# A softmax normalise moved between engines inside a software-pipelined transformer block

### Which function is being tuned?

```python
def _fq(x, delta, zp, n_bits):
    xi = _round_ste(x / delta) + zp
    xq = jnp.clip(xi, 0.0, 2.0 ** n_bits - 1.0)
    return (xq - zp) * delta
...
def _attn(x, ctx, wq, wk, wv, wo, bo, dq, dk, dv, dw):
    ...
    sim = jnp.einsum('bhid,bhjd->bhij', _fq(q, dq, 128.0, 8), _fq(k, dk, 128.0, 8)) * SCALE
    attn = jax.nn.softmax(sim, axis=-1)
    out = jnp.einsum('bhij,bhjd->bhid', _fq(attn, dw, 0.0, 8), _fq(v, dv, 128.0, 8))
    out = out.transpose(0, 2, 1, 3).reshape(b, n, D)
    return out @ wo + bo
h1 = _ln(x, ln1_g, ln1_b)
x = _attn(h1, h1, ...) + x          # 16 heads of 16 features
h2 = _ln(x, ln2_g, ln2_b)
x = _attn(h2, context, ...) + x
h3 = _ln(x, ln3_g, ln3_b)
hg = h3 @ ff_w1 + ff_b1
a, g = jnp.split(hg, 2, axis=-1)
x = a * jax.nn.gelu(g, approximate=False) @ ff_w2 + ff_b2 + x
```

### What was edited?

Three edits. The normalise of step 1 goes from eight POOL instructions to one DVE instruction over all eight heads, right behind the reciprocal of that half. The reciprocal for the half of step 2 is taken within step 2, ahead of the DVE job `v2`, and not at the start of step 3's work. On ACT the rows of the second layer norm (`h2`) come after the exponentials of step 3, where they came after the jobs of step 2. The semaphore of the normalise is split in two, one for each parity, since two engines now add to it.

```diff
--- before.py
+++ after.py
@@ -64,8 +64,9 @@
     [("up", 7), ("v1", 0), ("wo2", 0)],
     [("v1", 1), ("wo2", 1), ("down", 0)],
 ]
-SUM_BEFORE = {8: "ln1T", 14: "v1", 15: "v1"}
+SUM_BEFORE = {2: "v2", 8: "ln1T", 14: "v1", 15: "v1"}
 SCORES_LAST = (8, 12, 14)
+DVE_NORM = (1,)
 FIRST_FULL = 3
 NL = 3
 SLOT = {job: n for n, job in enumerate(job for step in JOBS for job in step)}
@@ -234,7 +235,8 @@
         emptied = [sem(f"emptied{b}") for b in range(NL)]
         scores_done = sem("scores_done"); pv_done = sem("pv_done")
         max_done = sem("max_done"); shift_done = sem("shift_done"); exp_done = sem("exp_done")
-        total_done = sem("total_done"); inv_done = sem("inv_done"); norm_done = sem("norm_done")
+        total_done = sem("total_done"); inv_done = sem("inv_done")
+        norm_done = [sem(f"norm_done{r}") for r in range(2)]
         pt_in = [sem(f"pt_in{r}") for r in range(2)]; o_done = sem("o_done")
         hi_done = {k: sem(f"{k}_hi") for k in ("ctxT", "ln1T", "ln2T", "ln3T")}
         bn_done = [sem(f"bn_done{s}") for s in (1, 2, 3)]
@@ -368,7 +370,7 @@
             def turn(it, t):
                 n, r = it.duo(t), t % 2
 
-                sp.wait_ge(norm_done, n + 1)
+                sp.wait_ge(norm_done[r], unit(it, t) + 1)
                 sp.sem_inc(sp_waited, 1)
                 wait(sp, pv_done, n - 1)
                 sp.sem_inc(sp_waited, 1)
@@ -624,7 +626,7 @@
                 if q == 0:
                     act.wait_ge(shift_done, n + 1)
 
-                    wait(act, norm_done, n - 1)
+                    wait(act, norm_done[r], unit(it, t))
                 for h in range(4 * q, 4 * q + 4):
                     kw = {"accum_out": total[:, r, h:h + 1]} if q >= 2 - ACT_SUMS[t] else {}
                     last = act.activation(ex[:, r, h * P:(h + 1) * P], S[:, 2 * r + q, (h % 4) * P:(h % 4 + 1) * P],
@@ -668,7 +670,7 @@
 
             def layer_norms(it, t):
                 i = it.i
-                if t == 2 and it.has(-1):
+                if t == 3 and it.has(-1):
                     ln_norm(1, h2, xa, i - 1)
                 if t == 5 and it.has(-2):
                     ln_norm(2, h3, x2, i - 2)
@@ -689,11 +691,11 @@
                     b, bt = it.back(t - 3)
                     if bt % 2 and b.has_duo(bt):
                         o_out(b, bt)
-                    if t == 5:
+                    if t in (3, 5):
                         layer_norms(it, t)
                     for j in jobs[early:]:
                         job(it, *j)
-                    if t != 5:
+                    if t not in (3, 5):
                         layer_norms(it, t)
 
             run(act, body)
@@ -823,8 +825,21 @@
                 if ACT_SUMS[t] < 2:
                     dve.wait_ge(total_done, total_count(it, t))
 
-                wait(dve, norm_done, n - 1)
+                wait(dve, norm_done[r], unit(it, t))
                 dve.reciprocal(inv_total[:, r, :], total[:, r, :]).then_inc(inv_done, 1)
+
+            def normalise(it, t):
+
+                n, r, att = it.duo(t), t % 2, t // 8
+                dve.wait_ge(inv_done, n + 1)
+
+                wait(dve, pt_in[r], unit(it, t) * 16)
+                dve.sem_inc(dve_waited, 1)
+                low = pn[:, r, :].bitcast(U8).rearrange("p (h k b) -> p h k b", k=P, b=2)
+                dve.scalar_tensor_tensor(out=low[:, :, :, 0], in0=heads(ex[:, r, :]),
+                                         scalar=inv_delta[:, 4 * att + 3:4 * att + 4],
+                                         in1=inv_total[:, r, :].unsqueeze(2).to_broadcast([P, 8, P]),
+                                         op0=ALU.mult, op1=ALU.mult).then_inc(norm_done[r], 1)
 
             def sums_within(it, t):
 
@@ -961,6 +976,8 @@
                     if b1.has_duo(t1) and not sums_within(b1, t1):
                         row_sum(b1, t1)
                         sum_inverse(b1, t1)
+                        if t1 in DVE_NORM:
+                            normalise(b1, t1)
                     layer_norms(b1, t1)
                     for j in b1.step_jobs(t1):
                         if late(b1, t1, *j):
@@ -1012,7 +1029,7 @@
                     last = pool.tensor_scalar(low[:, h, :, 0], ex[:, r, h * P:(h + 1) * P],
                                               inv_total[:, r, h:h + 1], inv_delta[:, 4 * att + 3:4 * att + 4],
                                               ALU.mult, ALU.mult)
-                last.then_inc(norm_done, 1)
+                last.then_inc(norm_done[r], 1)
 
             def ln_rstd(it, st, g):
 
@@ -1035,7 +1052,7 @@
                 i = it.i
                 for t in range(STEPS):
                     b1, t1 = it.back(t - 1)
-                    if b1.has_duo(t1):
+                    if b1.has_duo(t1) and t1 not in DVE_NORM:
                         normalise(b1, t1)
                     if t == 1 and it.has(-1):
                         ln_rstd(it, 1, i - 1)
```

### What does the profiler show before the change?

One profiled execution on the slowest core, in us unless ns is written; L12 is line 12 of the kernel. 1 busy time (PEld: TensorE's weight loads), 2 busy tenths in 40 slices (PEclk: granted clock), 3 DMA queues, 4 the chain that ended last, 5 costly groups with the idle time before them and its releaser, 6 DMA issues.

```text
span 2835.6 us, 65961 instructions
## 1 busy us (share of the span) xinstructions
PE 2591.5 (91%) x16476; PEld 1938.8 (68%) x16476; DVE 2168.7 (76%) x4384; ACT 2201.1 (78%) x8062; POOL 2280.8 (80%) x4582
## 2 busy tenths in 40 slices
PE   5669999999999999999999999999999999999888
PEld 4447767776776677677677767767676676767666
DVE  5787787888777878777778778788877787878752
ACT  3578888888888787888888888888888878788751
POOL 3698888888888888888888888888888888888841
PEclk8689999999999999999999999999999999999999
DMA  4243333334333333333333333333433333333311
GB/s 132 64 90 80 82 80 80 79 86 90 75 80 88 79 83 82 80 81 82 82 83 83 83 81 80 82 78 86 90 75 81 87 79 83 82 82 79 66 37 26
DMA packets 622483, 226.66 MB, mean 80 GB/s; under 512 B 548816, under 2 KB 617808, under 8 KB 621904
## 3 DMA queue, kind: packets, MB, share of 16 engines
q1 hardware_dynamic: 616880, 223.43, 35.5%
q10 hardware_dynamic: 5280, 0.41, 0.2%
HBM read 55.99 MB, written 16.78 MB: 26 GB/s over the span
## 4 chain that ended last, share of the span: by engine, by line
POOL 30%; PE 26%; ACT 17%; issue 15%; DVE 9%; DMA 2%; DVEq 0%; POOLq 0%; ACTq 0%; SPq 0%
POOL pn L1012 26%; PE L L464 17%; ACT ex L630 11%; PE L L485 4%; POOL rstd L1026 2%; PE L L456 2%; DVE total L819 2%; DMA pt<-pn 2%; PE O L561 2%; PE S L545 1%; DVE bn L928 1%; ACT hq_hi L645 1%; ACT L630 1%; ACT gelu L658 1%; DVE hq_lo L857 1%
## 5 line engine op out<-in xcount | busy, mean ns | idle before, releaser
L1012 POOL TENSOR_SCALAR pn<-ex,inv_total,inv_delta 128x128 uint8<-128x128 f32 x4096 | 1888.7, 483 | 416.4 <-DVE inv_total L827 398.5
L630 ACT ACTIVATE ex<-S,shift 128x128 f32<-128x128 f32 x4096 | 1306.3, 386 | 339.7 <-POOL pn L1012 318.2
L795 DVE TENSOR_REDUCE negmax<-S 128x8 f32<-128x1024 f32 x512 | 621.1, 1213 | 212.0 <-PE S L545 205.5
L630 ACT ACTIVATION_READ_ACCUMULATOR ex<-S,shift 128x1 f32 x2432 | 562.5, 231 | 46.1 <-issue 46.1
L485 PE MATMUL L<-w,y 128*128 128x256 f32 x2048 | 485.9, 392 | 3.4 <-DVE xb L902 1.7
L464 PE MATMUL L<-hf_hi,w_hi 128*128 128x512 f32 x1024 | 437.5, 427 | 12.9 <-ACT gelu L658 12.0
L485 PEld LDWEIGHTS L<-w,y 128*128 128x128 f32 x2048 | 397.3, 199 | 62.1 <-DVE xb L902 3.1
L464 PE MATMUL L<-hf_lo,w_hi 128*128 128x512 f32 x1024 | 404.9, 395 | 0.0
L464 PE MATMUL L<-hf_hi,w_lo 128*128 128x512 f32 x1024 | 404.4, 395 | 0.0
L819 DVE TENSOR_REDUCE total<-ex 128x4 f32<-128x512 f32 (+1 forms) x352 | 272.3, 774 | 84.2 <-ACT ex L630 83.9
L561 PE MATMUL O<-pt,vp 128*32 128x128 f16 x4096 | 215.0, 225 | 99.4 <-DMA pt<-pn 98.3
(11 more groups left out here) (106 smaller groups left out, 4165.0 us busy)
## 6 DMA issues: line engine op xcount, KB each, us to landing
xin<-in_x SPq DMA_DIRECT2D x32, 512.0 KB, 3.8
xw<-in_x SPq DMA_DIRECT2D x32, 512.0 KB, 4.0
xr<-xw SPq DMA_DIRECT2D x32, 512.0 KB, 2.9
xin<-in_ctx SPq DMA_DIRECT2D x32, 512.0 KB, 3.7
out<-xb SPq DMA_DIRECT2D x64, 256.0 KB, 2.2
pt<-pn SPq DMA_TRANSPOSE x512, 3.0
y<-in_ff_w SPq DMA_DIRECT2D x2, 1024.0 KB, 5.9
w<-in_ff_w SPq DMA_DIRECT2D x1, 1024.0 KB, 10.0
```

Of the source, the lines that this page charges most:

```text
L630: last = act.activation(ex[:, r, h * P:(h + 1) * P], S[:, 2 * r + q, (h % 4) * P:(h % 4 + 1) * P], ACT.Exp, bias=shift[:, r, h:h + 1], sca ...
L795: dve.tensor_reduce(negmax[:, r, :], heads(S[:, 2 * r:2 * r + 2, :].rearrange("p a n -> p (a n)")), AX.X, ALU.max, negate=True).then_inc(m ...
L1012: last = pool.tensor_scalar(low[:, h, :, 0], ex[:, r, h * P:(h + 1) * P], inv_total[:, r, h:h + 1], inv_delta[:, 4 * att + 3:4 * att + 4], ...
```

### How fast was the old version?

| | us |
|---|---|
| median of 3 runs | 2835.14 (2833.16 to 2838.43) |
| profiled execution, its own time | 2837.38 |
| span of that profile | 2835.6 |
| PE busy | 2591.5 (91%) |
| POOL busy | 2280.8 (80%) |
| ACT busy | 2201.1 (78%) |
| DVE busy | 2168.7 (76%) |
| POOL, normalise `pn` (L1012), x4096 | 1888.7, 483 ns each |
| ACT, exponentials (L630), x4096 | 1306.3, 386 ns each |

### Did it help?

About level: a run takes 0.47% more time than it did.

The changed kernel is slower: 2851.14 us median against 2837.84 us for the kernel before, run beside it, seven runs of each, a ratio of 1.0047 (95% interval 1.0036 to 1.0057). A later comparison gave 2843.34 against 2834.91 us, 1.0031 (1.0020 to 1.0043).

What follows compares the result with a forecast made beforehand. POOL was taken to set the pace, with VectorE, once given the normalise, setting when POOL may start. About 0.3 us in each of 32 passes, 10 to 12 us in all, gave 2823 us, range 2798 to 2843 us.

Steps and rivals of the forecast that it cites:

- That VectorE would hold most of the gain back: Steps 1 to 3: most of the 3.9 us taken from POOL would not reach the end, as VectorE then sets POOL's start.
- The normalise was put at 1.25 us on VectorE: Step 1's moved normalise, 1024 elements a row: estimated at 1.25 us from a 740 ns operation and a 1.23 us reduction.
- VectorE's idle stretches of 0.25 and 0.78 us: Steps 2 and 3, waits for TensorE: they swallow 1.03 us, leaving VectorE 0 to 0.3 us later than before.
- The reciprocal of step 3: On VectorE: was at 1457.69, forecast to stay at 1457.7 to 1458.0.
- The start of POOL's work on step 3: About 0.5 us after step 3's reciprocal, at 1458.2 to 1458.5; before, it came shortly before 1458.64.
- The failed step: POOL's earlier start on step 3's half gains about 0.3 us in each of 32 passes, 10 to 12 us in all.
- TensorE's gap should nearly close: TensorE's 2.26 us wait for the transposed half of step 1 nearly goes, but its 72 us is not the gain.
- The later second layer norm costs nothing: Moving the second layer norm's rows later is free, since its transposes were held up by the same TensorE gap.
- The way named to the other side: Normalise takes 2 us or delays the exponentials; VectorE 0.5 us late each pass, about 2850 us; slower by over 0.2%: 0.21.

### Why was the prediction wrong?

The prediction was 2823 us, between 2798 and 2843 us, and faster; measured was 2851.14 us, slower by 0.47% (ratio 1.0036 to 1.0057).

**The main cause.** TensorE's clock. The change closes TensorE's wait of 2.28 us in step 3, but the time is not won: in every pass TensorE now gets to the scores of step 8 early and stands there 1.5 to 1.6 us for a cast on VectorE. Behind that idle time the granted clock fell from 2.4 to 1.2 GHz in the gate products (the first products of the feed-forward part, in step 7) in 11 of 24 passes of one trace and 10 of another. A pass behind such a fall took 85.06 us, one without 84.00 us. With 2.2 us of useless products put where TensorE waited, in the passes of the rolled loop alone, all falls in the 24 passes went, a pass took 83.86 us, and the kernel took 2830.94 us, against 2843.34 us for the changed kernel and 2834.91 us for the kernel before, run beside it. The same filling made the kernel before slower, 2872.96 us, so it is not the extra products that gain. The Trainium skill ("TensorE: Matmul & The Clock Gate", "What's actually happening") says that the clock gate is set "based on how busy the PE has been recently"; the 1.62 us of idle time ahead of the falls, and their absence when it was filled, agree, though 13 of the 24 waits had no fall behind them.

**Why the kernel before did not suffer from it.** There the clock fell earlier, in step 3 or 4, at the end of the 2.28 us of waiting or just behind it, in 16 of 24 passes. In exactly these TensorE, slowed, did not stand before step 8. In the 8 others it stood there 1.59 to 1.77 us, and none was followed by a fall in step 7. So the change took away the early falls and let the later wait stand in 24 of 24 passes in place of 8, and it is behind this wait that a fall costs 1.06 us.

**That VectorE would hold most of the gain back was right.** The normalise was put at 1.25 us on VectorE and took 1.29 us, with 0.24 us of waiting for its own reciprocal. VectorE's idle stretches of 0.25 and 0.78 us swallowed most of it, as said, and POOL (GpSimd), relieved of 3.9 us a pass, waited 1.82 and 1.05 us for the next two reciprocals. The reciprocal of step 3 came 0.44 us later than before, counted from the start of the pass, where 0 to 0.3 us had been forecast.

**The start of POOL's work on step 3 came at the late end of the forecast.** It was to lie between 1458.2 and 1458.5 us, in the time of the pass read before the change. Set to that pass, it came at 1458.4 in the mean of the passes without a fall. But before the change this work began at 1458.5, so the window meant a gain of 0 to 0.3 us, and the forecast took its upper end. Measured, the work on step 3 began 0.11 us earlier and that on step 4 0.12 us (59.02 against 59.13 and 67.08 against 67.20 us behind the start of the pass).

**The failed step: "The gain is thus about 0.3 us in each of 32 passes, 10 to 12 us in all".** Two things are wrong with it. First, of the 0.3 us only 0.18 us arrived (84.18 to 84.00 us), about 6 us over 32 passes (and 32 times 0.3 us is 9.6 us, a little under the sum given). Even that is not shown to come from POOL's earlier start: with useless products in TensorE's gap and no change on VectorE, the kernel before had passes of 83.88 us, about as short as those of the changed kernel with no fall. Second, and this turned the sign, the sum had no term for the clock. The prediction said that TensorE's gap should nearly close and then dropped it, since POOL set the pace; it did not ask where TensorE would stand instead. In the profiled execution the term is 10 passes x 1.06 us = 10.6 us, more than the 24 x 0.18 = 4.3 us that the rest brought; the sum, +6.3 us in these passes, is what was measured. The median of the changed kernel there is 8 us above the profiled execution, which would be some 8 more such passes. None of the other executions was traced; their mean granted clock was 0.968 to 0.972 of full speed against 0.972 in the profiled one, lowest in the two slowest, which points the same way.

**The fall of the clock in the kernel before was overlooked too.** Filling the gap of step 3 there with 3.9 us of products took the falls away, and a pass was 83.88 us instead of 84.18 us, but its first and last passes were 7.1 us longer, and the kernel took 2837.12 us against 2831.11 us for the kernel before, run beside it. Passes with a fall in step 3 or 4 took 84.15 us and those without 84.23 us, so no cost of such a fall can be seen. The change traded it for a rarer one that cost 1.06 us when it came, since the gate products are what ScalarE's gelu waits for: it waited 69.7 us for them over the run, against 60.8 us before.

**"The later second layer norm costs nothing" held in one comparison.** With these rows put back the kernel took 2846.01 us where the changed kernel took 2843.34 us, run beside it. But in another set it took 2832.56 us, with the kernel before at 2831.11 us and the changed kernel not run, so the question is not closed. Without the moved normalise it does not seem to hold: with that back on GpSimd, the rows left late and the reciprocal of step 2 left early, the kernel took 2870.30 us against 2831.11 us before; the two were not tried apart.

**The way named to the other side had the time but not the mechanism.** VectorE 0.5 us late in each pass was to give about 2850 us. The normalise did not take 2 us, the passes without a fall were not longer than before, and with the normalise still on VectorE the kernel with the filled wait took 2830.94 us.

**What stays open.** The same idle time of 1.6 us stood in every pass, and only some were followed by a fall; what picks them was not found. Nor was it found why the kernel with the rows put back took 2832.56 us in one set of runs and 2846.01 us in another. The only traces were of executions of 2844 us and more, with a mean granted clock of 0.972 and 0.971; the nine faster ones had 0.973 to 0.977. How many falls they had, and whether that is the whole difference, is not known.

### What carries over to other kernels?

Where a change removes a wait of TensorE without removing TensorE's dependence on a slower engine, expect the idle time to come back further down: find where, and read the granted clock of the work behind it, in both kernels, pass by pass. Here a fall of the clock ahead of work with slack was not to be seen in the length of a pass (84.15 against 84.23 us), and one ahead of products that others wait for cost 1.06 us. A mean over passes hides two kinds of passes; time each pass from one fixed instruction to the next before explaining the mean.

### What did the runs show of the hardware?

- Idle stretches of 1.6 us were at times followed by a fall of the clock; I had looked for trouble only in long waits. The Trainium skill has such a case ("TensorE: Matmul & The Clock Gate", "A second HAM failure mode: psum-queue depth-cycling"), where frequent short idle times between groups of matmuls make the clock swing. The traces here agree in part: with 1.5 to 1.6 us of waiting 11 of 24 passes had a fall right behind it, with the wait filled, 0 of 24. But in the kernel before 8 waits of 1.59 to 1.77 us at the same place had none behind them.
- Useless work can pay, if it stands in the right wait. The changed kernel with 2.2 us of extra products in step 6 was 12.4 us faster. The kernel before with the same products there was 38 us slower, and with 3.9 us of them in step 3 it was 6.0 us slower.
- A float32 product of 128x256 was two instructions, 0.22 us apart, 0.43 us in all; the extra work was twice what I had reckoned.
- VectorE had one idle stretch in each pass that nothing in the profile explains ("issue"). Before it was 0.46 us, in step 1; after the change it was 0.32 us, in step 15. In these places the change edits nothing; VectorE has 32 more instructions over the run; this was read from the two traces and not tried.
